# Own tokens' key products and gelus behind the score matmuls, key folding in steps 3 and 4, and pair 1's turn ahead of pair 0's results

### Which function is being tuned?

```python
x = _layernorm(x + _L0_attn_ref(x, ...))            # differential attention, 16 heads
x = _layernorm(x + _L0_xattn_ref(x, ctx_1024))      # cross attention
# product-key memory; mu and var are taken over all 32 * 128 tokens
xn = (x - mu) * rsqrt(var + BN_EPS) * gamma + beta
q = (xn @ w_q.T)...                                 # 2 halves, 8 heads, 128
sim = jnp.einsum('pbnhd,hkpd->pbnhk', q, keys)      # 32 keys per half and head
s, i = top_k(sim, 8)                                # then the best 8 of the 8 x 8 sums
scores, pk = top_k(all_scores, 8)
o = jnp.einsum('bnd,bnhkd->bnhk', inputs, key_in[idx])
o = gelu(o) * softmax(scores)
x = _layernorm(x + jnp.einsum('bnhk,bnhkd->bnd', o, key_out[idx]))
```

### Which lines change?

Three parts move. The key folding goes from steps B + 4 and B + 5 (B is 32) to single matmuls in the slots of steps 3 and 4, into the bank `pv_bank`, in place of part of the dummy matmuls (`keep_busy`), and its weights are loaded in step 1, not 9. The own tokens' key products go from steps B + 7 to B + 11 to behind the score matmuls of both pairs, with banks of their own per pair; ScalarE takes their gelus between parts of pair 0's choice. TensorE turns pair 1's indices ahead of both results of pair 0, and ScalarE copies pair 1's turn between the two extractions of pair 0.

```diff
+        OWN_BANKS = ((6, 7, 2, 3), (0, 1, 4, 5))
...
-                if i == 9:
+                if i == 1:
                     sp.dma_start(wq_s[:, :, :], w_q.rearrange("(g k) d -> k g d", k=KD)).then_inc(wq_in, 16)
...
             def folded_keys():
-                act.wait_ge(s2["weff_ps"], 2)
-                copy(w_eff[:, :], bank[4][:, :]).then_inc(s2["weff_ok"], 1)
+                act.wait_ge(s2["weff_ps"], 2 * PH)
+                copy(w_eff[:, :], pv_bank).then_inc(s2["weff_ok"], 1)
...
-                if i == B + 6:
+                if i == 4:
                     folded_keys()
-                if i == B + 9:
-                    nc.scalar.preload_act_table_set("gelu_and_others")
-                    gelu(0)
-                if i == B + 11:
-                    gelu(1)
...
             scores(0)
             scores(1)
+            best_known(0)
+            nc.scalar.preload_act_table_set("gelu_and_others")
+            gelu(0)
+            ranked(0)
+            gelu(1)
             nc.scalar.preload_act_table_set("exp_and_others")
-            choice(0)
             turned(0)
-            choice(1)
+            best_known(1)
+            ranked(1)
             extract(0, 0, range(2))
+            turned(1)
             extract(0, 1, range(2))
-            turned(1)
...
-                if i == 2 and c >= 2 or i == 3 or i == 4 and c < 3:
+                if i == 2 and c >= 2:
                     keep_busy(512, 256)
-                if i == 4 and c >= 3:
-                    keep_busy(512)
+                if i in (3, 4):
+                    fold_keys(i - 3, c)
+                    keep_busy(256)
...
+            def own_products(p):
+
+                for ch in range(4):
+                    for n in range(2):
+                        last = mm(bank[OWN_BANKS[p][ch]][:, 2 * T * n:2 * T * n + 2 * T], kin_t[:, 2 * ch + n, :],
+                                  x2t_own[:, 2 * p:2 * p + 2, :].rearrange("p a t -> p (a t)"), start=True, stop=True)
+                    last.then_inc(s2["ot_ps"], 1)
...
-            FOLD_AT = {B + 4: [0], B + 5: [1]}
-            OWN_AT = {B + 7: [(0, 0), (0, 1)], B + 8: [(0, 2), (0, 3)], B + 10: [(1, 0), (1, 1)],
-                      B + 11: [(1, 2), (1, 3)]}
...
             scores(0)
             scores(1)
+            own_products(0)
+            pe.wait_ge(s2["sim_ok"], 2 * PAIRS)
+            own_products(1)
+            pe.wait_ge(s2["gel_ok"], 4)
             turn(0)
-            pe.wait_ge(s2["sim_ok"], 2)
+            pe.wait_ge(s2["gel_ok"], 4 * PAIRS)
             weights(0, 0)
             weights(0, 1)
+            turn(1)
             pe.wait_ge(s2["g_ok"], 1)
             results(0, 0)
-            turn(1)
             pe.wait_ge(s2["g_ok"], 2)
             results(0, 1)
-            pe.wait_ge(s2["sim_ok"], 4)
             weights(1, 0)
             weights(1, 1)
```

More of the change, by code:

```diff
@@ L589, in gelu @@
                     nc.scalar.activation(gel[p][:, 2 * ch:2 * ch + 2, :, :],
-                                         bank[4 + ch][:, :].rearrange("p (j a t) -> p j a t", j=2, a=2),
+                                         bank[OWN_BANKS[p][ch]][:, :].rearrange("p (j a t) -> p j a t", j=2, a=2),
                                          ACT.Gelu).then_inc(s2["gel_ok"], 1)
@@ L684, in scores, with best_known @@
                     copy(sim[p][:, a, :, :, :].rearrange("p q h k -> p (q h k)"), bank[SIM_BANK[p] + a][:, :]).then_inc(s2["sim_ok"], 1)
-            def choice(p, between=()):
+            def best_known(p):
                 act.wait_ge(s2["topi_ok"], p + 1)
@@ L693, in choice, with ranked @@
                 nc.scalar.activation(se[p][:, :, :], sd[p][:, :, :], ACT.Exp).then_inc(s2["se_ok"], 1)
-                for q, h in between:
-                    extract(q, h, range(2))
+            def ranked(p):
                 act.wait_ge(s2["rank_ok"], p + 1)
@@ L1119, in turn_keys, with fold_keys @@
                         last.then_inc(s2["kint_ps"], 1)
-            def fold_keys(q):
-                if q == 0:
-                    pe.wait_ge(s1["s_max"], SLOTS * B)
+            def fold_keys(q, h):
+                if (q, h) == (0, 0):
                     pe.wait_ge(wq_in, 16)
[L1126 to L1142, removed]
+                    pe.wait_ge(s2["kt_ok"], 1)
+                    pe.wait_ge(s2["kint_ok"], 2)
+                at = NK * (PH * q + h)
+                r, k0 = h // (PH // 2), NK * (h % (PH // 2))
+                mm(pv_bank[:, at:at + NK], wq_s[:, PH * q + h, :], keys_t[:, r, q, k0:k0 + NK], start=True,
+                   stop=True).then_inc(s2["weff_ps"], 1)
+            def own_products(p):
[4 more added lines that the diff above has]
+                    last.then_inc(s2["ot_ps"], 1)
             def map_rows(k):
@@ L1151, in weigh @@
                 if n == 0 and b == 0:
-                    pe.wait_ge(s2["kint_ok"], 2)
+                    pe.wait_ge(s2["weff_ok"], 1)
                 for g in range(CG):
@@ L1283, in _ @@
                     turn_keys()
[L1284 to L1290, removed]
             pe.wait_ge(kout_in, 16 * JJ)
```

### What did one profiled run look like?

The page is one execution under the profiler, slowest core; times in us unless marked ns, Lnnn a source line. Parts: engine busy times, 40 slices in busy tenths (PEclk is TensorE's granted clock), DMA queues, the critical chain, the costliest instruction groups (busy, mean ns, idle before and its releaser), DMA issues.

```text
span 406.1 us, 13724 instructions; the slowest of 8 cores (399.6 to 406.1 us)
## 1 busy us (share of the span) xinstructions
PE 339.2 (84%) x4943; PEld 220.7 (54%) x4943; DVE 334.0 (82%) x1123; ACT 284.4 (70%) x793; POOL 206.5 (51%) x593
## 2 busy tenths in 40 slices
PE   8599999999999999999999999999989730035664
PEld 3354565566666666666656666666677410035564
DVE  5168789999999999999999999997465589998593
ACT  3234899999999999999999999989832531014220
POOL 0111243666678758777676857877663210652200
PEclk9699999999999999999999999999986885555856
DMA  2965595497545433763555445820000200000000
GB/s 58 189 119 114 88 114 119 94 210 145 108 95 117 108 81 82 107 127 85 82 101 111 71 93 82 70 66 6 2 2 0 104 0 1 0 4 5 2 16 16
DMA packets 90042, 30.39 MB, mean 75 GB/s; under 512 B 75768, under 2 KB 89080, under 8 KB 89848
## 3 DMA queue, kind: packets, MB, share of 16 engines
q1 hardware_dynamic: 89832, 29.45, 39.0%
q10 hardware_dynamic: 144, 0.07, 0.1%
HBM read 11.94 MB, written 0.26 MB: 30 GB/s over the span
## 4 chain that ended last, share of the span: by engine, by line
PE 68%; issue 11%; DVE 10%; POOL 4%; ACT 3%; DMA 2%; SPq 1%; POOLq 0%; DVEq 0%; ACTq 0%
PE psum L1205 16%; PE psum L1155 15%; PE psum L1166 7%; PE psum L1236 6%; PE psum L1211 4%; PE psum L1269 3%; PE psum L1230 3%; PE psum L1080 3%; DMA bias_t<-in_L_attn_b_proj 2%; PE psum L1325 2%; PE psum L1251 2%; DVE top L916 1%; PE psum L1278 1%; DVE topi L925 1%; PE psum L1247 1%
## 5 line engine op out<-in xcount | busy, mean ns | idle before, releaser
L798 DVE TENSOR_REDUCE nmax<-psum 128x4 f32<-128x512 f32 x256 | 171.8, 676 | 15.0 <-PE psum L1205 13.6
L604 ACT ACTIVATE p<-psum 128x512 f32<-128x512 f32 x256 | 145.7, 603 | 1.9 <-PE psum L1211 0.8
L1211 PE MATMUL psum<-q,k 32*128 32x128 bf16 x1024 | 90.2, 216 | 0.0
L1205 PE MATMUL psum<-k,q 32*128 32x128 bf16 x1024 | 84.9, 215 | 3.6 <-ACT p L604 1.2
L1205 PEld LDWEIGHTS psum<-k,q 32*128 32x128 bf16 x1024 | 52.7, 92 | 51.8 <-issue 28.8
L1155 PE MATMUL psum<-p,vp 128*32 128x256 f32 x1024 | 68.5, 385 | 0.0
L1211 PEld LDWEIGHTS psum<-q,k 32*128 32x128 bf16 x1024 | 56.0, 92 | 3.0 <-ACT p L604 1.8
L477 POOL TENSOR_TENSOR qk_parts<-qk_rest,qk_parts 128x128 bf16<-128x128 f32 x32 | 14.6, 456 | 73.6 <-ACT qk_parts L552 73.6
L552 ACT ACTIVATE qk_parts<-psum 128x384 bf16<-128x384 f32 x64 | 28.0, 490 | 22.7 <-PE psum L1236 22.5
L552 ACT ACTIVATE pv_s<-psum 128x512 f32<-128x512 f32 x64 | 38.2, 597 | 5.0 <-PE psum L1155 4.0
L1166 PE MATMUL psum<-ident_p,pv_s 128*128 128x128 f32 x256 | 40.3, 280 | 0.1
(11 more groups left out here) (180 smaller groups left out, 740.7 us busy)
## 6 DMA issues: line engine op xcount, KB each, us to landing
xT_all<-in_xT SPq DMA_DIRECT2D x8, 256.0 KB, 3.3
x_all<-in_x SPq DMA_DIRECT2D x8, 256.0 KB, 3.3
cT_all<-in_ctxT SPq DMA_DIRECT2D x8, 240.0 KB, 3.0
c_all<-in_ctx SPq DMA_DIRECT2D x8, 240.0 KB, 3.4
iota_t<-const_iota SPq DMA_DIRECT2D x1, 1024.0 KB, 4.8
gel<-in_L_ffn_key_in SPq DMA_DIRECT2D x4, 128.0 KB, 9.1
k<-qk_parts SPq DMA_TRANSPOSE x32, 3.3
q<-qk_parts SPq DMA_TRANSPOSE x32, 3.3
```

Of the source, the lines that this page charges most:

```text
L604: nc.scalar.activation(p32[:, k, :], st_bank[k % 2][:, :], ACT.Exp, scale=SCALE).then_inc(s1["exp_ok"], 1)
L798: nc.vector.tensor_reduce(nmax[b % 2][:, MC * k:MC * k + MC], s_bank[k % 2][:, :].rearrange("q (g k) -> q g k", g=MC), AX.X, ALU.max, nega ...
L1205: last_s = mm(s_bank[at % 2][:, cols], q4[scored % DEEP][rows, slot, :], k4[scored % DEEP][rows, slot, :], start=True, stop=True)
L1211: last_st = mm(st_bank[k % 2][:, cols], k4[b % DEEP][rows, slot, :], q4[b % DEEP][rows, slot, :], start=True, stop=True)
```

### What were the times without the change?

| what | value |
|---|---|
| median of three runs | 405.58 us (405.0 to 407.38) |
| the profiled execution, span of its slowest core (core 1) | 406.1 us |
| spans of the eight cores | 399.6 to 406.1 us |
| PE busy | 339.2 us (84%) |
| DVE busy | 334.0 us (82%) |
| ACT busy | 284.4 us (70%) |
| POOL busy | 206.5 us (51%) |
| granted TensorE clock of core 1, mean | 0.896 |

### What was expected?

It took no engine as full where the change acts, the end hanging on a chain through all; 405.6 - 4.7 + 4.3 = 405.2 us, set to 404.7 for a possibly shorter standstill, range 401.0 to 407.4 us.

### What happened to the run time?

Run time went up by 3.4%.

The kernel after took 420.1 us (median of 4 runs, 418.62 to 420.57) against 406.09 us for the kernel before (4 runs). The ratio is 1.0335, with a 95% interval of 1.0307 to 1.0364: 14 us slower. Some executions of a kernel come out some per cent longer, with a lower clock on one die; medians here are over all executions, ratios and their intervals over the others. The profiled execution spans 417.8 us on its slowest core, core 7. All eight cores are longer: 411.1 to 417.8 us against 399.6 to 406.1 us.

What follows compares the result with a forecast made beforehand.

Steps and rivals of the forecast that it cites:

- The early part costs about 0.3 us: Steps 3 and 4: the earlier 1 MB load together with the key folding there costs about 0.3 us more.
- The drain gives back 5.5 us: Drain: key folding and key products leave TensorE's order, 11.4 us in all; about half, some 5.5 us, comes back.
- The score matmuls meet the lower clock, 0.5 us: Score matmuls after the drain: they may run at the lower TensorE clock, costing 0.5 us more.
- The gelus fit into pair 0's choice: ScalarE during pair 0's choice: the table load and gelus fit into its idle time.
- Pair 1's turn comes 3.3 us sooner: Pair 1's turn, no longer behind pair 0's first results: VectorE's 4.97 us idle before pair 1's one-hots shrinks by 3.3 us.
- This does not reach the end, as GpSimd's product stands still amid the one-hots, 4.3 us lost: Memory part: GpSimd's gelu product ends near the last one-hots, so pair 1's weights start at 388.4 instead of 384.1 us.

### Why was the prediction wrong?

The forecast was 404.7 us in a range of 401.0 to 407.4 us, and the kernel took 420.1 us. The steps, one by one:

- **The early part costs about 0.3 us.** This is the step that failed: by the medians of the cores, the first finished batch came 15.4 us later (116.3 against 100.9 us). The change loads 1 MB of query weights in step 1 and makes TensorE wait for it at the start of step 3, for 3.89 us on the slowest core, and it thins the dummy matmuls of steps 3 and 4. The granted clock then fell from 1.00 (2.4 GHz) to 0.50 (1.2 GHz) and stayed there to about 60 us, while TensorE was busy all the time. Both causes were shown singly. With the early load and the wait alone added to the kernel before it took 420.0 us, the whole loss; in that run one core that waited 2.7 us kept its clock and finished its first batch 10.1 us ahead of one that waited 3.8 us and lost it for 27 us. The stretch from the end of the wait to the first finished batch took 75.2 us on the core that kept its clock, and 85.5 and 86.4 us on the two that lost it for 27 us, so the clock cost 10 to 11 us there; on the cores of the kernel after, at the low clock for 27 to 34 us, the same stretch took 86.6 to 89.4 us, the folding included. With the dummy matmuls alone thinned in the kernel before, it took 410.7 us. How the two add up was not settled. Together with the folding they had all eight cores at the low clock for 27 to 34 us; with the wait alone it was 0 to 27 us, and the median core finished its first batch at 109.85 us in the one profiled execution, against 116.3 us.
- **The load's traffic and the folding work, which the 0.3 us was for, are not what brings the clock down.** With folding in steps 3 and 4 on data already there, the early load kept and dummy matmuls of 512 and 256 columns, the clock stayed at 1.00 and the kernel took 408.2 us, 2.25 us more than the kernel before. Once the clock is down the folding does matter: with the wait and these same dummy matmuls beside the folding, the clock was low for 34 to 41 us and the kernel took 425.6 us, where the wait without folding gave 0 to 27 us and 420.0 us. The prediction had priced exactly these two, and took no account of what a wait or thinner filler does to the clock, although the filler is in the diff as removed lines and the row of clocks before shows a dip near 15 us, behind idle time.
- **The drain gives back 5.5 us.** Right in kind, a little large: from the first to the last finished batch the kernel after took 213.7 us against 218.0 us, a gain of 4.3 us. With the folding left in the drain, the gain was 3.0 us.
- **The score matmuls meet the lower clock, 0.5 us.** They did, and it cost about twice that: the first two took 2.06 us in the chain that ended last, against 1.11 us, so 0.95 us.
- **The gelus fit into pair 0's choice.** Right: ScalarE ran pair 0's gelus from 350.71 to 352.77 us and took `rankf` right behind them. From the start of the top-8 work to the end of pair 0's indices only 0.2 us was added (338.49 to 358.49 us, against 326.26 to 346.05 us).
- **Pair 1's turn comes 3.3 us sooner.** Right: VectorE's idle time before the one-hots fell from 4.97 to 1.60 us.
- **This does not reach the end, as GpSimd's product stands still amid the one-hots, 4.3 us lost.** The collision came, but the other way round and smaller. GpSimd's product started at 391.21 us, beside the end of VectorE's `xhot`, and finished in 2.81 us; it was VectorE's `yhi` that stood, 2.83 us where it had needed 0.68. The results behind the product ran at the low clock, 3.68 us against 1.97 us. Pair 1's weights then started 10.55 us behind pair 1's indices (387.13 to 397.68 us), against 9.41 us before (374.70 to 384.11 us): 1.1 us lost, not 4.3.

With the early part undone (load, filler and folding as before, the rest as after) the kernel took 404.9 us against 405.5 us, ratio 0.9988 (0.9968 to 1.0008): the late part as a whole is no gain that can be told from zero. The forecast's terms for it, 5.5 us back against 0.5 and 4.3 us lost, come to 0.7 us gained, and 0.6 us was measured; that is luck, as the first and the last were both too large. In that run the memory part was 1.95 us longer by the medians of the cores; the score matmuls and the results at the low clock are in that, and it was not taken apart further. What put the time outside the range is the early part. The main cause of the 14 us is TensorE's clock at 0.50 from about 30 to 60 us, set off by a wait of 2.5 to 4.9 us for an early load and, by itself more weakly, by thinner filler; the folding matmuls, or the longer steps that they make, then kept it down for longer.

The Trainium skill, in "TensorE: Matmul & The Clock Gate", section "HAM oscillation — how this bites in real kernels", says that a wait for a DMA between bursts of matmuls brings the clock back down, and that the next burst starts at the low clock. This trace agrees: 0.50 behind a wait of 3.89 us. The same skill, in "SBUF — State Buffer", section "SBUF: two separate sides", says that VectorE and GpSimd share a port pair, and that where the VectorE instruction has two inputs in SBUF and the GpSimd one reads SBUF, one of them holds it for a whole instruction while the other stands. `yhi` has two such inputs (`yhot` and `whi`). The 2.83 us of `yhi` alongside a GpSimd product of 2.81 us agree with it.

### What carries over to other kernels?

A wait put at the head of a stage where dummy matmuls hold the clock up must be priced with the clock, not with its length: here 3 to 5 us of wait became 14 us on the slowest core, and cores of one execution differed by 12 us with it. Work that needs late data goes into such a stage only with the data there and the filler left as it was (408.2 us, still 2.25 us over the kernel before), and after the change the row of granted clocks is read before the busy shares. Where an engine's order is changed to let one transfer or turn go first, ask what the engine does next and whose product it then waits for; here 3.4 us won at the turn were spent in front of the next matmuls.

### What did the runs show of the hardware?

- Beside the folding the clock did not return for 27 us or more behind the wait, although TensorE was busy 10.00 of 10.00 us: with score matmuls of 32 rows, folding matmuls of 32 columns and filler of 256 or 768 columns per slot, it stayed at 0.50. It came back 4 to 11 us behind the last folding matmul, on all eight cores of the three profiled executions with folding in steps 3 and 4 in which it had fallen. Longer filler kept the clock up when it was up (408.2 against 411.5 us, both without the wait) but did not bring it back beside the folding (425.6 against 420.1 us, both with the wait). Without folding, filler like it had the clock back after 3 and 7 us on two cores, and only after 17 to 27 us on five others. Why it holds but does not reliably restore was not settled.
- A full busy share does not keep the clock up: with thin filler and folding but no wait, it fell to 0.50 behind a window in which TensorE was busy 4.00 of 4.00 us.
- In the kernel before, three of the eight cores kept 1.00 all through the first 60 us and five dipped somewhere between 12 and 24 us; the first finished batch came at 98.2 to 99.5 us on the three and at 100.8 to 103.2 us on the five. A part of the spread between the cores is thus the clock of the first steps.
- Two cores that waited 2.7 us in the same run did not fare alike: one kept 1.00, the other ran at 0.50 for 17 us, from about 26 to 43 us. And one that waited 4.94 us had the clock back after 7 us.
